# The order of TensorE's work in a steady tile of a recommender's two dense layers

### Which function is being tuned?

```python
cont_emb = emb_table[:13][None, :, :] * conts[:, :, None]
cate_emb = emb_table[cates]
cc = concatenate([cont_emb, cate_emb], axis=1)          # 2048 x 39 x 64
gram = einsum('bfd,bgd->bfg', cc, cc)
X = concatenate([cont_emb flat, cate_emb flat, gram[:, ROWS, COLS]], axis=1)
X = relu(layernorm(X @ W1 + b1))                        # 1024 wide
X = relu(layernorm(X @ W2 + b2))                        # 1024 wide
out = sigmoid(X @ Wout + bout)
```

### What does the change do?

The file defines STEADY twice, and the second definition is the one that counts. The change deletes the second, so that the first counts. It also deletes a second copy of four constants: FIRST is defined again right behind, and the other three have the same values above, so this part alters nothing.

```diff
 STEADY = (0, "own 1", 1, 2, 3, "factor prev", 4, "own 2", "late prev", 13, 14, "own 3", 15, 16, 17, 18, 5,
           "gram 0", 6, "gram 1", 7, "gram 2", 8, "gram 3", 9, 10, "next 0", 11, 12)
-FIRST = (V_TILES - 1, 0, 1, 2)
-V_BEHIND = {3: 3, 6: 4, 9: 5}
-V_LAST = 5
-IN_FLIGHT = 4
-
-
-STEADY = (0, "own 1", 1, 2, 3, "factor prev", 4, "own 2", "late prev", 13, 14, "own 3", 5, 15, 16, 17, 18, 6, 7,
-          "gram 0", 8, "gram 1", 9, "gram 2", 10, "gram 3", 11, "next 0", 12)
 FIRST = (0, 1, 2, 3, "own 1", 4, 5, 6, "v 4", "own 2", 7, 8, "v 5", "own 3", 9, 10, "gram 0", "gram 1", 11,
          "gram 2", "gram 3", "next 0", 12)
```

### What did one profiled run look like?

How to read it: one execution, slowest core, us unless ns; L and a number is a source line. 1 busy time by engine, 2 the same in 40 slices (tenths; PEclk the granted TensorE clock), 3 DMA queues, 4 the chain that set the end, 5 groups by cost and what they waited for, 6 DMA issues and landing times.

```text
span 837.6 us, 11922 instructions
## 1 busy us (share of the span) xinstructions
PE 754.2 (90%) x3583; PEld 606.1 (72%) x3583; DVE 581.7 (69%) x1735; ACT 512.2 (61%) x974; POOL 474.1 (57%) x451
## 2 busy tenths in 40 slices
PE   6678789898899989889898988989899999999995
PEld 1446568686787868668687867878678888888884
DVE  7447586867678676867768676786778556556668
ACT  2486586767667576856757676675768444454451
POOL 6776677675767757666666767767100233444332
PEclk9898899999999999999999999999999999999998
DMA  9999667683847858485765848566555201111100
GB/s 265 193 163 104 30 52 22 53 42 30 50 21 51 24 47 47 26 51 20 52 20 48 46 25 49 24 50 22 85 180 199 75 26 52 50 50 34 41 0 1
DMA packets 26233, 50.69 MB, mean 61 GB/s; under 512 B 10413, under 2 KB 10669, under 8 KB 26208
## 3 DMA queue, kind: packets, MB, share of 16 engines
q0 software_dynamic: 13344, 13.71, 43.0%
q1 hardware_dynamic: 10128, 27.97, 10.4%
q10 hardware_dynamic: 2736, 8.71, 2.6%
HBM read 41.96 MB, written 8.40 MB: 60 GB/s over the span
## 4 chain that ended last, share of the span: by engine, by line
PE 59%; DVE 13%; DMA 12%; POOL 7%; issue 6%; ACT 3%; ACTq 0%; DVEq 0%; POOLq 0%
PE acc L530 18%; PE acc L532 17%; PE acc L531 17%; DMA h_scratch<-h_row 11%; POOL xb L495 7%; PE gr L596 1%; DVE dots L1180 1%; DVE g_still L1100 1%; DVE cc_rows L1131 1%; PE gr L554 1%; DVE dots L1172 1%; ACT h_row L831 1%; DVE x_hl L1092 1%; PE gr L699 1%; PE tr L699 1%
## 5 line engine op out<-in xcount | busy, mean ns | idle before, releaser
L495 POOL DMA_INDIRECT xb<-in_L_rec_emb_table,idx x416 | 404.9, 973 | 182.6 <-issue 123.7
L530 PE MATMUL acc<-w_hi,x_hl 128*128 128x512 f32 x416 | 180.4, 434 | 40.1 <-DVE x_hl L1092 38.7
L532 PE MATMUL acc<-w_hi,x_hl 128*128 128x512 f32 x416 | 169.9, 408 | 0.0
L531 PE MATMUL acc<-w_lo,x_hl 128*128 128x512 f32 x416 | 169.3, 407 | 0.0
L530 PEld LDWEIGHTS acc<-w_hi,x_hl 128*128 128x128 f32 x416 | 83.1, 200 | 61.8 <-DVE x_hl L1092 38.8
L514 POOL TENSOR_TENSOR raw_lo<-raw_lo,raw_hi 128x1024 f32<-128x1024 f32 x14 | 33.5, 2395 | 163.3 <-ACT raw_lo L978 156.3
L530 PE MATMUL acc<-w_hi 128*128 128x512 f32 x256 | 101.2, 395 | 0.0
L532 PE MATMUL acc<-w_hi,w_lo 128*128 128x512 f32 x256 | 100.0, 391 | 0.0
L531 PE MATMUL acc<-w_lo,w_hi 128*128 128x512 f32 x256 | 99.6, 389 | 0.0
L779 ACT CAST g_still<-x_hl 64x384 fp32r<-64x384 f32 (+1 forms) x128 | 96.7, 755 | 2.4
L532 PEld LDWEIGHTS acc<-w_hi,x_hl 128*128 128x128 f32 x416 | 82.1, 197 | 19.4
(11 more groups left out here) (119 smaller groups left out, 1285.7 us busy)
## 6 DMA issues: line engine op xcount, KB each, us to landing
raw_lo<-in_L_rec_W SPq DMA_DIRECT2D x26, 512.0 KB, 8.3
h_scratch<-h_row ACTq DMA_DIRECT2D x16, 512.0 KB, 6.7
raw_hi<-h_scratch SPq DMA_DIRECT2D x16, 512.0 KB, 3.7
xb<-in_L_rec_emb_table,idx POOLq DMA_INDIRECT x416, 5.4
raw_hi<-in_L_rec_W SPq DMA_DIRECT2D x6, 512.0 KB, 7.0
raw_hi<-in_L_rec_b SPq DMA_DIRECT2D x1, 512.0 KB, 4.3
raw_hi<-in_L_rec_ln_g SPq DMA_DIRECT2D x1, 512.0 KB, 5.2
raw_hi<-in_L_rec_ln_b SPq DMA_DIRECT2D x1, 512.0 KB, 6.0
```

What stands on the lines that cost most here:

```text
L495: nc.gpsimd.indirect_dma_start(out=xb[:, f * DIM:(f + 1) * DIM], out_offset=None, in_=emb, in_offset=bass.IndirectOffsetOnAxis(ap=idx[:, p ...
L530: nc.tensor.matmul(o, a, w, start=first, stop=False)
L531: nc.tensor.matmul(o, a, v, start=False, stop=False)
L532: return nc.tensor.matmul(o, b, w, start=False, stop=last)
```

### How fast was the old version?

| | us |
|---|---|
| timed runs, median of 3 | 843.84 (842.03 to 844.03) |
| profiled execution, its own time | 839.65 |
| its span, first to last instruction | 837.6 |

### Faster or slower?

The kernel now needs 4.9% less time.

The changed kernel takes 801.18 us (median of 10 runs, 794.88 to 806.63), the kernel before 842.94 us (10 runs beside them): a ratio of 0.951, 95% interval 0.947 to 0.955, or 41.8 us. The forecast was 805, in a range of 797 to 817. The profiled execution took 803.68 us, 36.0 less than the profiled one of before.

What follows compares the result with a forecast made beforehand. Bound: a chain from gram 0 through VectorE and the store to k-tile 0, TensorE partly idle. 35.4 - 2 - 3 + 8.2 = 38.6 us off 839.65 gives 801.0; timed median 4.2 higher, so 805, range 797 to 817.

Steps and rivals of the forecast that it cites:

- The store term: Store of h1_row lands 0.3 us later with more gathers beside it, in ten tiles: 3 us lost.
- the order: TensorE's tiles 2 to 14: two k-tiles moved from ahead of gram 0 to behind it, 13 x 2.72 = 35.4 us gained.
- the give-away of the filled idle: Before k-tile 0: tiles with little idle become TensorE-bound and miss the full gain, 2 us lost, bounds 0 and 4.
- the clock: Nine of thirteen tiles have a half-clock stretch after the wait before k-tile 0; nearly all go, 8 us gained.
- The loop: Gram 0 releases take_dots 0, norm, store, VectorE's transposes and split, then k-tile 0; it forces 2.84 us idle a tile.
- The covers: Copies before gram 0, root, tail before k-tile 16 stay in time; costed at nothing, a 0.3 us shortfall would cost 4.
- the sign that line 530's wait falls under 10 us: TensorE's total wait at line 530 for VectorE's low halves (line 1092) falls from 34.4 to under 10 us.
- A: Rival: TensorE's clock stays slow, gain 30.4, time 813 us; chance 0.12.
- C: Rival: the norm, released by k-tile 18, not gram 0, becomes the chain's start; gain 26, 818 us; chance 0.06.
- B: Rival: the store grows by 1.1 us and takes the place of the idle; gain 27.6, 816 us; chance 0.10.
- D: Rival: GpSimd's gathers, at 1.418 us each, become the bound and the kernel 4 us slower, 848; chance 0.04.
- E: Rival: the change does nothing, order unused or a round off TensorE holds the tile; 844 us; chance 0.04.

Runs made afterwards that it cites:

- the norm alone: K-tiles 15 to 18 put ahead of 5 in the kernel before, fills and next transposes left where they were: 844.09 us beside 840.74, ratio 1.001.
- The half move: Fills and next transposes one k-tile earlier than in the kernel before, k-tiles 5 and 15 to 18 as there: 809.93 us beside 840.74, ratio 0.961.

### Why was the prediction right, and where its terms were off?

**The forecast as a whole.** The mechanism was right. The store term and the order came out at their size; the give-away of the filled idle and the clock did not, and the sum held because misses offset each other.

**The loop.** Right: gram 0, not k-tile 18, starts it (1.001 for the norm alone), and the store is what it waits for (with half of the gathers the order of before runs in 808.51 us, 809 expected).

**The order.** Right in its size: k-tile 0 to gram 0 was put at 19.04 us and is 18.99.

**The covers.** Right: gram 0 waits for no copy, k-tile 16 for no tail, and the 0.12 us by which gram 0 was to come last behind the root held; the 0.4 us foretold for VectorE's wait is 0.38.

**The clock.** Right in kind: between k-tile 0 and gram 0 nine tiles with a low stretch became one, and that one stands behind the longest wait. The half move, whose waits before k-tiles are 1.3 us or less, has none in its steady tiles. The size was less than the 8.2 us put: by the way from k-tile 0 to gram 0, eight slow tiles of tiles 3 to 14 had cost 7.0 us and the one left costs 1.0, so 6 us came back. In tile 15 the slow stretch did not go, it moved: it lies now beside a longer wait for the pair features (1.93 us before, without one):

```profile
591.54 0.90 PE L560 MATMUL tr<-ident,feats 128*128 128x128 f32 x3 [2.41 <-DVE feats L1137]
...
591.47:594.88 3.41, 3.34 (x10) 2.77 (x11) 1.90 (x17) 2.40 (x4) 0.00 (x0) 0.50 0.51 199
```

**What the filled idle gives away, and the store.** The store's own term was right: the thirteen stores, from issue to VectorE's start behind them, have a mean of 7.10 us in the profiled execution where before it was 6.87, so 0.23 us longer, 3.0 us in all as put. The give-away was mis-sized. The stores spread from 5.1 to 9.3 us (before 5.4 to 7.6). The eight of 7.1 us or more each left a wait before k-tile 0 that is 6.5 to 6.6 us less than the store (in the tile above 7.84 and 1.25 us); the five of 6.7 us or less left none. A short store gives nothing and a long one is paid in full. What the five fall short of 6.58 us sums to 4.4 us, where I put 2, with 4 as the bound. So the eight waits sum to 14.1 - 2.8 = 11.3 us, 0.87 a tile, where about 0.5 was to be left, and the sign that line 530's wait falls under 10 us was missed.

**Where luck helped.** The rows that begin and end the part that the order can change, k-tile 4 of tile 2 before and after, and k-tile 0 of tile 15 after (before at 595.04):

```profile
127.45 0.50 PE L530 MATMUL acc<-w_hi,x_hl 128*128 128x512 f32 x1 [0.32 <-DVE x_hl L1092]
...
128.17 0.50 PE L522 MATMUL acc<-w_hi,x_hl 128*128 128x512 f32 x1 [0.32 <-DVE x_hl L1084]
...
558.28 0.47 PE L522 MATMUL acc<-w_hi,x_hl 128*128 128x512 f32 x1 [0.88 <-DVE x_hl L1084]
```

(595.04 - 127.45) - (558.28 - 128.17) = 37.5 us were gained here, 1.1 less than the sum's 38.6; 0.7 us were lost ahead of it and 0.8 behind, which makes the 36.0. That it came so near has a cause that the sum did not hold: in four of the five tiles without a wait before k-tile 0 TensorE took 18.2 to 18.5 us to gram 0, not 19.0, in part because the wait before k-tile 4 is gone there too. These 2.7 us stand against the larger give-away and the smaller clock. The median is luck as well: the sum added 4.2 us because the timed runs of before lay that much above the profiled one; after the change their median lies 2.5 us below it, 4 us under the 805. The runs themselves range over 12 us.

**The gathers.** The pauses went as foretold (10.9 us in 5 waits for the factor transposes, from one in nearly every tile), and no group comes late for TensorE. What I had not seen is the last section's first point.

**The rivals.** A and C fell by the runs above. Of B a part is true: the mean store did not grow by 1.1 us, single ones did by more. The rule of the Trainium skill named for it ("DMA: Bandwidth & Descriptors", "Queues, rings and completion order"), that a DMA engine takes turns between its queues packet by packet, goes with what half of the gathers do to the store, 3.0 us instead of 6.7. The upper end of the store's growth did not come. D fell: GpSimd's gathers stayed near 1.25 us apart while they landed later. E fell with the result.

### What carries over to other kernels?

When an engine idles once a round for a chain that goes through other engines, find the point in its own order that starts the chain and move work from ahead of that point to behind it; nothing needs to become faster. Where the slowest link varies from round to round, do not count on the full gain from filling the idle up to its mean: short links give nothing back and long ones are paid. Then look at which queue lost its pauses by that: here the gathers did, and the store among them became less even.

### What did the runs show of the hardware that was not expected?

**Without pauses the gathers can fall behind from tile to tile.** In the third set's run of the changed kernel, the landing of the gathers in four stretches in a row (407 to 440, 440 to 475, 475 to 497 and 497 to 514 us):

```profile
DMA to landing us min/median/max: 6.5/7.9/8.5
...
DMA to landing us min/median/max: 6.9/8.8/10.4
...
DMA to landing us min/median/max: 8.4/9.7/11.0
...
DMA to landing us min/median/max: 3.4/4.7/5.5
```

The stores of the same run that were issued in the first three stretches, and in the tile from 514 us on:

```profile
DMA to landing us min/median/max: 6.4/6.4/6.4
...
DMA to landing us min/median/max: 8.1/8.1/8.1
...
DMA to landing us min/median/max: 10.8/10.8/10.8
...
DMA to landing us min/median/max: 4.9/4.9/4.9
```

And the one gather of GpSimd between them that had to wait:

```profile
502.49 0.94 POOL L487 DMA_INDIRECT xb<-in_L_rec_emb_table,idx  x1 [7.11 <-PE tr L560]
```

Gathers land later and later until a store of 10.8 us stops TensorE for 4.22 us; that stops GpSimd for 7.11 us, and behind the pause a gather lands in 4.7 us and the store in 4.9. So in these stretches the gathers, issued 1.25 us apart, came a little faster than the transfers drained, and the pause let them catch up. With half of the gathers the landing stays at 3.3 us (median).

This is not so at all times. In the same run the median landing stays at 6.5 to 6.7 us from 325 to 430 us, without a pause. And the second set's run of the changed kernel with VectorE's features reordered has hardly a pause (no two gathers start more than 1.9 us apart from 150 to 535 us) and the same 1.25 us, but no such climb; its gathers from 150 to 560 us:

```profile
DMA to landing us min/median/max: 3.7/6.2/8.0
```

How fast the transfers drain differs, then, with the rate of issue the same.

**The same kernel differs by 3% between sets.** The kernel before took 841 us in two sets and 816 in one, each on another chip. The kernel with one k-tile ahead of the next transposes ran in both kinds. Its gathers from 150 to 560 us in the quick set, then in the slow one:

```profile
DMA to landing us min/median/max: 2.4/5.2/7.5
```

```profile
DMA to landing us min/median/max: 3.4/6.7/10.3
```

Landings are later by 1.5 us and the median store by 1.1 us (5.2 and 6.3), with a time of 784.5 and 800.11 us. That the transfers make this difference fits the runs; what makes the transfers differ, the chip or something else that changed between the sets, was not tried and stays open.
